# Recurrent attention: three transposes move from TensorE to transposing DMAs

**Profile.** How to read it: one execution, slowest core, us unless ns; L and a number is a source line. 1 busy time by engine, 2 the same in 40 slices (tenths; PEclk the granted TensorE clock), 3 DMA queues, 4 the chain that set the end, 5 groups by cost and what they waited for, 6 DMA issues and landing times.

```text
span 2191.8 us, 43542 instructions; the slowest of 8 cores (2182.1 to 2191.8 us)
## 1 busy us (share of the span) xinstructions
PE 1741.2 (79%) x14918; PEld 973.1 (44%) x14918; DVE 1358.6 (62%) x2316; ACT 1075.6 (49%) x1707; POOL 868.2 (40%) x747
## 2 busy tenths in 40 slices
PE   4979989999977653578888888888888887868756
PEld 2434444444444332244555554555555455534431
DVE  5355655655437643766667776666776666757747
ACT  0057566665736431255654555654555564535620
POOL 2001111110013103376666776666687666643200
PEclk9989999999879875789999999999999999988975
DMA  9514656754639978301122112212112211149779
GB/s 213 82 49 98 132 124 131 150 132 118 152 80 230 300 184 162 114 32 59 51 76 73 45 68 78 68 59 77 59 49 78 78 49 59 39 135 312 200 258 331
DMA packets 91193, 262.17 MB, mean 120 GB/s; under 512 B 13888, under 2 KB 22081, under 8 KB 90596
## 3 DMA queue, kind: packets, MB, share of 16 engines
q1 hardware_dynamic: 52404, 176.89, 25.0%
q0 software_dynamic: 33968, 65.72, 17.1%
q10 hardware_dynamic: 4608, 16.78, 2.2%
HBM read 232.00 MB, written 80.48 MB: 143 GB/s over the span
## 4 chain that ended last, share of the span: by engine, by line
PE 53%; DVE 12%; issue 11%; POOL 9%; ACT 9%; DMA 4%; POOLq 1%; DVEq 0%; ACTq 0%; SPq 0%
PE bF L1997 11%; PE aF L476 6%; PE aF L517 5%; PE bF L2007 4%; PE bF L2111 3%; ACT Wslot L576 3%; PE aO L532 3%; PE aS L552 3%; PE f_F L1075 3%; POOL htok L2573 2%; POOL xout L1902 2%; DMA Wslot<-aWv 2%; POOL xout L1898 2%; PE aF L484 1%; DVE b_m L2374 1%
## 5 line engine op out<-in xcount | busy, mean ns | idle before, releaser
L576 ACT ACTIVATE Wslot<-aS,cvals_s 128x1024 bf16<-128x1024 f32 (+3 forms) x384 | 327.8, 900 | 173.3 <-PE aS L552 172.6
L1997 PE MATMUL bF<-xout,Wslot 128*128 128x256 bf16 x2048 | 269.3, 291 | 23.2 <-ACT hfeat L2232 8.3
L1898 POOL TENSOR_TENSOR xout<-b_m,b_hf 128x1024 bf16<-128x1024 bf16 x128 | 250.0, 1964 | 63.5 <-DVE b_m L2374 63.1
L1997 PEld LDWEIGHTS bF<-xout,Wslot 128*128 128x128 bf16 x2048 | 204.1, 104 | 82.6 <-issue 46.7
L2374 DVE TENSOR_TENSOR b_m<-bB,b_xx 128x1024 bf16<-128x1024 f32 x128 | 155.4, 1215 | 57.8 <-PE bB L1959 55.8
L552 PE MATMUL aS<-aQf,aKf 64*128 64x512 bf16 (+3 forms) x768 | 133.8, 344 | 24.6 <-ACT Wslot L576 18.3
L532 PE MATMUL aO<-aVaug,Wslot 128*128 128x65 bf16 x2304 | 129.8, 199 | 26.4 <-DVE Wslot L658 24.5
L2232 ACT ACTIVATE hfeat<-bF 128x512 bf16<-128x512 f32 x128 | 76.2, 595 | 148.7 <-PE bF L1997 148.6
L2562 POOL TENSOR_TENSOR b_rk<-hfeat 128x1024 bf16<-128x1024 bf16 x32 | 69.9, 2184 | 193.2 <-ACT hfeat L2232 193.2
L2111 PE MATMUL bF<-Wslot,b_ygT 128*128 128x512 bf16 x512 | 133.0, 407 | 6.8 <-ACT b_vt L2239 4.9
L532 PEld LDWEIGHTS aO<-aVaug,Wslot 128*128 128x128 bf16 x2304 | 91.4, 100 | 83.8 <-issue 72.4
(11 more groups left out here) (354 smaller groups left out, 3776.4 us busy)
## 6 DMA issues: line engine op xcount, KB each, us to landing
xin<-x1d SPq DMA_DIRECT2D x64, 512.0 KB, 6.4
xin<-x SPq DMA_DIRECT2D x32, 512.0 KB, 7.4
xout<-x SPq DMA_DIRECT2D x32, 512.0 KB, 6.3
x1d<-xout SPq DMA_DIRECT2D x32, 512.0 KB, 4.1
x2d<-xin SPq DMA_DIRECT2D x32, 512.0 KB, 2.6
xin<-x2d SPq DMA_DIRECT2D x32, 512.0 KB, 3.3
x3d<-xin SPq DMA_DIRECT2D x32, 512.0 KB, 4.2
xin<-x3d SPq DMA_DIRECT2D x30, 512.0 KB, 8.9
```

The source lines that it names most:

```text
L576: e_ex.inc(a.activation(Pk[:, :, qo:512], psS[i % 2][:, :, 0:512 - qo], AF.Exp, bias=cvals[:, 1:2], scale=0.125), s)
L1898: return eng.tensor_tensor(dst, mm[:].rearrange("p (a o q) -> p a o q", a=2, o=2), hf[n % 2][:, 2 * s:2 * s + 2, :].unsqueeze(1).broadcast_to(
L1997: mm = t.matmul(ps[:, o * 256:(o + 1) * 256], w[:, dc, oc * 128:(oc + 1) * 128], mixb[:, sl, dc, :], start=(dc == 0), stop=(dc == NDC - 1))
```

**Old kernel.**

| what | value |
|---|---|
| time, median of 3 runs | 2199.57 us (2194.28 to 2293.58) |
| span of the profiled execution, slowest core | 2191.8 us (cores: 2182.1 to 2191.8) |
| PE, DVE, ACT, POOL busy, of the span | 79%, 62%, 49%, 40% |
| from 1300 to 1500 us: PE, DVE, ACT, POOL busy | 169.24, 140.16, 110.01, 138.18 us of 200 |
| same stretch: granted TensorE clock, share of the DMA engines, moved | 0.95, 0.19, 64 GB/s |
| chain that ended last, by engine | PE 53%, DVE 12%, issue 11%, POOL 9%, ACT 9%, DMA 4% |

**Computes.**

```python
def _L0_attn_b_ref(x, ...):            # x: (8, 4096, 1024), normalised
    xx = shift_by_one_token(x) - x
    xxx = x + xx * maa_x
    lora = jnp.tanh(xxx @ maa_w1).reshape(B, T, 5, D_MIX)
    m = jnp.einsum('btfd,fdc->fbtc', lora, maa_w2)
    xw, xk, xv, xr, xg = (x + xx * (maa_i + m[i]) for i in w, k, v, r, g)
    r, k, v = xr @ Wr, xk @ Wk, xv @ Wv
    g = jnp.tanh(xg @ gate_w1) @ gate_w2
    w = time_decay + jnp.tanh(xw @ decay_w1) @ decay_w2
    wdec = jnp.exp(-jnp.exp(w))
    # per head of 64: y_t = r_t (S + u k_t v_t),  S = wdec_t S + k_t v_t
    y = _wkv6(r, k, v, wdec, u)
    yn = (yh - mu) / jnp.sqrt(var + 0.00064) * ln_g + ln_b   # per head
    return yn * g @ Wo
```

**Modification.** The tiles LT, KT and YT leave the lists of TensorE and ScalarE. Each becomes one transposing DMA from SBUF to SBUF on SyncE's queue, issued in a fixed order among the queue's loads (LN, `ldx`, and `ldr` behind ST) and stores (S2, ST). Each transfer waits for its source to be written and for its destination to be free. The tile of the transposed tokens gets 16 columns ahead of its tokens in place of one, and ScalarE copies the last token of a block into column 15 of the next one (PC). Readers of the three tiles wait for the transfers in place of ScalarE's copies.

```diff
--- before.py
+++ after.py
@@ -1602,8 +1602,8 @@
         maax = bsb("maax", (128, 8), F32)
         td = bsb("td", (128, 8), F32)
         m01 = bsb("m01", (128, 512), BF16)
-        hfx = [bsb(f"hf{i}", (128, 8, BL + 1), BF16) for i in range(2)]
-        hf = [h[:, :, 1:BL + 1] for h in hfx]
+        hfx = [bsb(f"hf{i}", (128, 8, BL + 16), BF16) for i in range(2)]
+        hf = [h[:, :, 16:BL + 16] for h in hfx]
         xx = bsb("xx", (128, 8, BL), BF16)
         mm_ = [bsb(f"m{i}", (128, 1024), BF16) for i in range(2)]
         lr = bsb("lr", (97, 512), BF16)
...
                 "act": [
...
-                    ("V", n + 1, 0, 1), ("MX", n + 1, 1, 2), ("LT", c + 5),
-                    ("V", n + 1, 1, 0), ("YT", c + 1), ("EX", c + 3, 0), ("RB", c + 2),
-                    ("KT", c + 2), ("V", n + 1, 1, 1),
+                    ("V", n + 1, 0, 1), ("MX", n + 1, 1, 2), ("PC", n + 2),
+                    ("V", n + 1, 1, 0), ("EX", c + 3, 0), ("RB", c + 2),
+                    ("V", n + 1, 1, 1),
...
                 "sp": [
-                    ("S2", c + 5), ("LN", c + 4), ("ST", c - 2), ("LN", c + 5),
-                    ("S2", c + 6), ("ST", c - 1),
+                    ("S2", c + 5), ("ST", c - 2), ("LN", c + 4), ("KT", c + 1),
+                    ("LT", c + 4), ("YT", c), ("ST", c - 1), ("LN", c + 5),
+                    ("LT", c + 5), ("S2", c + 6), ("YT", c + 1), ("KT", c + 2),
                 ],
             }[eng]
...
         e_w["sm"] = Ev(ctx, "wld0", range(2), 16)
         e_wv = [Ev(ctx, f"wld{i + 1}", range(i, 8, 2), 16) for i in range(2)]
+        e_lt = [Ev(ctx, f"b_lt{i}", range(i, 32, 2), 16) for i in range(2)]
+        e_yt = Ev(ctx, "b_yt", range(32), 16)
+        e_kt = Ev(ctx, "b_kt", range(32), 16)
...
-                if k == "LT":
-                    ps = f_free(t, tok)
-                    a_["LN"].wait_ge(t, ("LN", tok[1]))
-                    pst = ps[:].bitcast(BF16)
-                    for dc in range(NDC):
-                        mm = t.transpose(pst[:, dc * 128:(dc + 1) * 128],
-                                         htk[tok[1] % 2][:, dc * 128:(dc + 1) * 128],
-                                         identb[:])
-                elif k == "P2":
...
-                elif k == "KT":
-                    ps = f_free(t, tok)
-                    d_["MU"].wait_ge(t, ("MU", tok[1]))
-                    pst = ps[:].bitcast(BF16)
-                    for dc in range(NDC):
-                        mm = t.transpose(pst[:, dc * 128:(dc + 1) * 128],
-                                         khf[:, dc, :], identb[:])
...
-                    a_["KT"].wait_ge(t, ("KT", q))
+                    e_kt.wait_ge(t, q)
...
-                if k == "LT":
-                    n, c = tok[1] // 2, tok[1] % 2
-                    if c == 0 and n >= 1:
+                if k == "PC":
+
+                    n = tok[1]
+                    if n >= 1:
                         g_["XX"].wait_ge(a, ("XX", n - 1))
-                    if c == 0 and n >= 2:
-                        for pr in range(3):
-                            mix_done(a, n - 2, pr)
-                        d_["XXX"].wait_ge(a, ("XXX", n - 2))
-                    p_["LT"].wait_ge(a, tok)
-                    src = bank(tok)[:].bitcast(BF16).rearrange(
-                        "p (a q) -> p a q", q=128)
-                    if c == 1:
-
-                        a.activation(hfx[(n + 1) % 2][:, :, 0:1],
-                                     src[:, :, 127:128], AF.Identity)
-                    ins = a.activation(hf[n % 2][:, :, c * 128:(c + 1) * 128],
-                                       src, AF.Identity)
+                    e_lt[1].wait_ge(a, 2 * n + 1)
+                    ins = a.activation(hfx[(n + 1) % 2][:, :, 15:16],
+                                       hf[n % 2][:, :, BL - 1:BL], AF.Identity)
                 elif k == "XA":
...
-                elif k == "KT":
-                    q = tok[1]
-                    if q > 0:
-                        p_["E"].wait_ge(a, ("E", q - 1))
-                    p_["KT"].wait_ge(a, tok)
-                    ins = a.activation(kht[:], bank(tok)[:].bitcast(BF16),
-                                       AF.Identity)
...
-                    p_["YT"].wait_ge(a, tok)
-                    ins = a.activation(
-                        ygT[:, :, (q % 2) * 128:(q % 2 + 1) * 128],
-                        bank(tok)[:].bitcast(BF16).rearrange(
-                            "p (a q) -> p a q", q=128), AF.Identity)
...
-                    a_["LT"].wait_ge(v, ("LT", 2 * n + 1))
+                    for i in range(2):
+                        e_lt[i].wait_ge(v, 2 * n + i)
...
-                        p_["KT"].wait_ge(v, ("KT", q - 1))
+                        e_kt.wait_ge(v, q - 1)
...
-                        p_["YT"].wait_ge(v, ("YT", q - 1))
+                        e_yt.wait_ge(v, q - 1)
...
-                    a_["LT"].wait_ge(gp, ("LT", 2 * n + 1))
+                    for i in range(2):
+                        e_lt[i].wait_ge(gp, 2 * n + i)
+                    if n > 0:
+                        a_["PC"].wait_ge(gp, ("PC", n - 1))
                     h = hfx[n % 2]
-                    ins = gp.tensor_tensor(xx[:], h[:, :, 0:BL], h[:, :, 1:BL + 1],
+                    ins = gp.tensor_tensor(xx[:], h[:, :, 15:BL + 15], hf[n % 2],
                                            ALU.subtract)
...
+            def lt(g):
+                n, c = g // 2, g % 2
+                if c == 0 and n >= 1:
+                    g_["XX"].wait_ge(s_, ("XX", n - 1))
+                if c == 0 and n >= 2:
+                    for pr in range(3):
+                        mix_done(s_, n - 2, pr)
+                    d_["XXX"].wait_ge(s_, ("XXX", n - 2))
+                a_["LN"].wait_ge(s_, ("LN", g))
+                e_lt[c].inc(s_.dma_start_transpose(
+                    out=hf[n % 2][:, :, c * 128:(c + 1) * 128], in_=htk[c]), g)
+
+            def yt(q):
+                if q >= 2:
+                    p_["WO"].wait_ge(s_, ("WO", q - 2, 1))
+                d_["G"].wait_ge(s_, ("G", q, 1))
+                e_yt.inc(s_.dma_start_transpose(
+                    out=ygT[:, :, (q % 2) * 128:(q % 2 + 1) * 128], in_=yg), q)
+
+            def kt(q):
+                if q > 0:
+                    p_["E"].wait_ge(s_, ("E", q - 1))
+                d_["MU"].wait_ge(s_, ("MU", q))
+                e_kt.inc(s_.dma_start_transpose(
+                    out=kht[:].rearrange("p (a q) -> p a q", q=128),
+                    in_=khf[:].rearrange("p a q -> p (a q)")), q)
+
...
+            for g in range(2):
+                lt(g)
...
             for tok in order["sp"]:
-                if tok[0] == "S2" and tok[1] >= 2:
+                if tok[0] == "LT" and tok[1] >= 2:
+                    lt(tok[1])
+                elif tok[0] == "YT":
+                    yt(tok[1])
+                elif tok[0] == "KT":
+                    kt(tok[1])
+                elif tok[0] == "S2" and tok[1] >= 2:
                     st2(tok[1])
```

More of the change, by code:

```diff
@@ L1667, in around @@
                     ("WO", c - 1, 0), ("LA", n + 1), ("GW", n), ("MX", n + 1, 0, 0),
-                    ("MX", n + 1, 0, 1), ("D", c + 1), ("KT", c + 1), ("LB", n + 1),
+                    ("MX", n + 1, 0, 1), ("D", c + 1), ("LB", n + 1),
                     ("W", c + 1, 0), ("G", c, 0), ("G", c, 1), ("W", c + 1, 1),
@@ L1672, in around @@
                     ("MX", n + 1, 1, 1), ("DW", n + 1), ("K", n + 1, 0),
-                    ("PW", n + 1, 0), ("K", n + 1, 1), ("YT", c), ("K", n + 1, 2),
+                    ("PW", n + 1, 0), ("K", n + 1, 1), ("K", n + 1, 2),
                     ("PW", n + 1, 1), ("MX", n + 1, 1, 2), ("MX", n + 1, 1, 3),
                     ("K", n + 1, 3), ("MX", n + 1, 2, 0), ("G", c + 1, 0),
-                    ("PW", n + 1, 2), ("LT", c + 4), ("PW", n + 1, 3), ("R", n + 1, 0),
+                    ("PW", n + 1, 2), ("PW", n + 1, 3), ("R", n + 1, 0),
                     ("MX", n + 1, 2, 1), ("R", n + 1, 1), ("P2", c + 6, 0),
@@ L1679, in around @@
                     ("G", c + 1, 1), ("R", n + 1, 2), ("R", n + 1, 3),
-                    ("V", n + 1, 0, 1), ("P2", c + 7, 1), ("LT", c + 5),
-                    ("V", n + 1, 1, 0), ("YT", c + 1), ("KT", c + 2),
+                    ("V", n + 1, 0, 1), ("P2", c + 7, 1),
+                    ("V", n + 1, 1, 0),
                     ("V", n + 1, 1, 1), ("W", c + 2, 0), ("D", c + 2),
@@ L1687, in around @@
                     ("RB", c + 1), ("LA", n + 1), ("LN", c + 4), ("GW", n),
-                    ("KT", c + 1), ("LB", n + 1), ("MX", n, 2, 1), ("SQ", c + 1),
+                    ("LB", n + 1), ("MX", n, 2, 1), ("SQ", c + 1),
                     ("MX", n + 1, 0, 0), ("DW", n + 1), ("MX", n + 1, 0, 1),
@@ L1691, in around @@
                     ("K", n + 1, 0), ("W", c + 2, 0), ("W", c + 2, 1), ("PW", n + 1, 0),
-                    ("W", c + 3, 0), ("K", n + 1, 1), ("YT", c), ("K", n + 1, 2),
```

(44 more changed lines are left out.)

**Outcome.** The kernel now needs 0.97% more time.

The changed kernel takes 2215.35 us (median of 4 runs, 2212.05 to 2218.48) where the kernel before takes 2194.28 us beside it (median of 3 runs, 2190.41 to 2199.57): the ratio is 1.0097 with a 95% interval of 1.007 to 1.0123. The change is slower, by 1%. The time is inside the stated range, but on the other side of the kernel before.

What follows compares the result with a forecast made beforehand. It took the loop's chain of waits to go mostly through TensorE's groups; 2199.6 us less 59 us of transposes, with 5 us of gaps gained and 5 us lost at the ends, gave about 2140 us, likely between 2095 and 2260.

Steps and rivals of the forecast that it cites:

- 6 x 0.61 = 3.7 us per turn, 59 us in 16 turns: Recurrent attention loop, TensorE: six transposes of 0.61 us removed per turn save 3.7 us, 59 us in 16 turns.
- GpSimd can start as soon as it is free: Handover to GpSimd's neighbour difference: tokens turned earlier, with 0.62 us of TensorE and about 1.1 us of ScalarE on the chain.
- A few us come back at the first and last turns: First and last turns of the loop: nothing hides a transfer's landing there, 5 us lost.
- A transpose was estimated at 4 to 7 us: Six 256 KB transfers per turn on one queue: each transpose takes 4 to 7 us, hidden by the order of work.
- The rival: Transfer queue: 12 us per transpose, six need 72 us against 65, about 2312 us; slower by over 2% given 0.26.

**Why the prediction was wrong.**

**The main cause.** The change is 1.0% slower because it brings three costs that outweigh a small gain. The first neighbour difference on GpSimd comes 12.6 us later at the start, since the first two token transposes land 11.8 and 10.2 us after their issue on the slowest core; with the tokens turned on TensorE again the start was back at 10.0 us. The new layout of the tokens slows GpSimd's additions from 1.96 to 2.12 us; with the inputs shifted against each other by 8 bytes the changed kernel's loop fell by 7.9 us, and with the layout alone, all transposes on TensorE, the kernel was 1.2% slower. And the neighbour difference, set free by the early tokens, blocks VectorE's key product in every second chunk (4.62 us in place of 1.21); holding it until the products are done took 6.7 us off the loop by itself, and another 7.7 us once the additions were fast. With these last two undone the loop is 7.2 us shorter than before the change, and that is all that six transposes off TensorE were seen to be worth.

How the last two costs reach the time is not settled. In the changed kernel the product is blocked in every turn, but 65 of 96 turns still take 64.9 us, as before. Most of the loop's loss is in 18 turns of 67.5 us, in which TensorE's granted clock is 0.89 in place of 0.92. Holding the difference back left none of over 66 us; moving an input of the additions by 8 bytes left 11, of 66.5 us. What makes one turn long and the next not, and what holds the others near 64.8 us in kernels with different work, no run shows.

**"6 x 0.61 = 3.7 us per turn, 59 us in 16 turns."** This is the step that failed most. It took busy time of one engine as time of the turn. The chain of waits of the kernel before could have told: in most turns of the loop it holds two of the six transposes on TensorE, one of the tokens (L1919) and one of the outputs (L2102), and none of the keys (start us, us, what):

```profile
1372.34 0.61 PE bF L2102 x8
...
1398.46 0.62 PE bF L1919 x8
...
1437.19 0.61 PE bF L2102 x8
```

That is 1.2 us per turn, 20 us in 16, and also this is time on one chain and no promise: the loop got 7.2 us shorter at best. With seven of eight transposing matmuls left out of the kernel before, and nothing added, it became 1.0% slower. Even the busy time did not fall as summed. Over turns 3 to 14 of the eight cores TensorE was busy for 54.5 us per turn before, 52.3 in the change and 51.6 with both costs of the loop taken out: 2.3 and 2.9 us less, not 3.7. The granted clock there is 0.92 in the mean in place of 0.945, and the matmuls that are left take longer. How much of the missing gain of about 50 us went to the clock and how much had never been on the chain was not separated.

**"GpSimd can start as soon as it is free."** It did, and this was counted as a gain. It was a loss. The old handover by TensorE and ScalarE, which looked like 2 us to be saved, held the difference back to 1465.25 us, when VectorE's key product (1464.13, 1.21 us) was ending. Nothing in the program made that order; the timing did. The trace of the kernel before showed how narrow it was, with the difference and the next product 0.02 us apart.

The Trainium skill states the rule behind it on the page SBUF — State Buffer, section "Who interferes with whom": a VectorE instruction with two inputs in SBUF contends with a GpSimd instruction that reads SBUF, and the one that comes second waits until the first has finished. The trace agrees: 4.62 us in place of 1.21 beside a difference of 4.05 us, and, with seven of eight transposing matmuls left out, 4.02 in place of 0.68.

**The layout.** The prediction has no term for it. The 16 columns in place of one were in the diff, made for the transposing DMA, and they moved an input of ten GpSimd additions per turn. GpSimd's part of the chain stood in the profile.

**"A few us come back at the first and last turns", 5 us.** The place was right, the size was not: the start alone lost 12.6 us, and the last turn 1.6 us. The landing times that it went by, 3.3 to 6.4 us, are medians of the whole span; at the start plain loads of 512 KB took a median of 11.1 us to land in the kernel before as well. Issuing the transposes ahead of the loads brought 3 us of it back; turning the tokens on TensorE brought back all.

**What was right.** A transpose was estimated at 4 to 7 us, hidden by the order of work: in the loop it lands in 3.0 to 4.4 us in the median, and nothing waits for one. The rival, 12 us each and a queue that fills up to 2312 us, did not come about, and its reason, two-byte pieces, is not in the trace: between 1300 and 1700 us the 36 transposes of 256 KB and some small transfers take 38801 packets of under 512 bytes, about 250 bytes each.

**What to carry to other kernels.**

A wait that you remove may have been what kept two other engines out of each other's way: before moving work that releases something, look at what will run beside the released operation, and put the order that matters into the program. Before an engine's busy time is counted as a gain, see how much of it lies on the chain, and then what the turn loses when that time is taken out with nothing in its place; here even that run moved the order of two other engines, so look at single turns and not at the mean alone. When a change needs a new layout, price the layout on every other reader of the tile, and try it alone. And price a transfer by what lands at the same moment, not by the median of the whole span.

**What the runs showed of the hardware.**

- GpSimd's addition of two bf16 inputs of 128 x 1024 took 2.12 us in the new layout, and 1.89 us when one of its inputs was moved by 4 elements (8 bytes), with the same shapes and engines around it. In the kernel before, where the rows have one column ahead in place of 16, it took 1.96 us on average.
- VectorE's product of two SBUF inputs took 1.21 us alone and 4.62 us when GpSimd's difference had started 0.5 us earlier; its product with one input in PSUM (L2374, L2334) kept its 1.2 us beside GpSimd's additions.
- The first two transposing DMAs took 9.17 us to issue and 11.8 and 10.2 us to land, at a moment when plain loads took 9.6 to 11.1 us; later ones took 1.23 us to issue in the median, about one in six of them over 1.5 us.
- Taking work off TensorE and granting it less clock went together in some kernels only. Turns 3 to 14 were granted 0.945 before and 0.915 in the change, but the turns of up to 65.2 us with seven of eight transposing matmuls left out were granted 0.95. In the changed kernel TensorE idled for 4 us at the key product, and then it was granted 0.66 of full speed between 1425 and 1430 us, and 0.50, the lower of its two levels, between 1427 and 1429.
